# Row combinations on VectorE, normalising on ScalarE, transfers three units ahead, and output weights from precombined taps

### Which function is being tuned?

```python
def block(x):                                   # x: (2, 128, 128, 96), float32
    x = x + attention(gn(x))                    # gn: 32 groups of 3 channels, over all positions
    return x + motif(gn(x))

def attention(x):
    qkv = conv1x1(x, w_qkv) + b_qkv             # 96 -> 288
    qkv = depthwise3x3(qkv, w_dw) + b_dw
    q, k, v = split(qkv)                        # 4 heads of 24 channels, over 16384 positions
    q, k = q / norm(q), k / norm(k)             # norms over the positions
    attn = softmax(q @ k.T * temperature)       # 24 x 24 for each head
    return conv1x1(attn @ v, w_out) + b_out
```

### What was edited?

The row combinations move from GpSimd to VectorE. Normalising moves from VectorE to ScalarE and is cut in two: z is only centred, and the reciprocal deviation is multiplied in where the high and the low part are taken. High parts, low parts and transfers run three units ahead of the convolution instead of two. The copy from xa to xb is issued on ScalarE's queue. The output weights come from products with v weights that are already combined over the rows of taps, 14 with the two for the output bias instead of 18 with sums behind them; they are split bank by bank straight from PSUM, and their transfers go out on two queues.

```diff
...
+            pool.wait_ge(wv_out, 1)
+            nc.gpsimd.tensor_tensor(wv_sum[:], wv_t[:, 0:3, :], wv_t[:, 6:9, :], ALU.add).then_inc(lined, 1)
+            nc.gpsimd.tensor_copy(k["wv_u"][:, 0:3, :], wv_t[:, 0:3, :])
+            nc.gpsimd.tensor_copy(k["wv_u"][:, 9:12, :], wv_t[:, 6:9, :])
+            pool.wait_ge(lined, 4)
+            nc.gpsimd.tensor_tensor(k["wv_u"][:, 3:6, :], wv_sum[:], wv_t[:, 3:6, :], ALU.add)
+            nc.gpsimd.tensor_tensor(k["wv_u"][:, 6:9, :], wv_sum[:], wv_t[:, 3:6, :], ALU.subtract)
...
-            for j in range(2 * KK):
-                at = 2 * C + HH * (j // KK)
+            for j in range(KK):
                 last = nc.tensor.transpose(ps_wv[:, j // 5, (j % 5) * CV:(j % 5) * CV + CV],
-                                           w_full[:, j % KK, at:at + HH], k["ident"][0:CV, 0:CV])
+                                           w_full[:, j, 2 * C:3 * C], k["ident"][0:CV, 0:CV])
             last.then_inc(turned, 1)
...
-    MOVES = 6
+    MOVES = 5
+    AHEAD = 3
...
+        WF_SCALE = (WSCALE, 0.5 * WSCALE, 0.5 * WSCALE, WSCALE)
+        wf_bank = lambda i: (ps_w[:, i, :] if i < 2 else ps[1][:, i - 2, :])
+        wf_at = lambda i: wf_bank(i)[0:CV, 0:3 * C].rearrange("p (t o) -> p t o", o=C)
+        by_dx = lambda t, lines, dx: t[lines].rearrange("p (a b) o -> p a b o", b=3)[:, :, dx, :]
...
-                sp.dma_start(flat(xb, u)[0:C], flat(xa, u)[0:C]).then_inc(done, 16)
...
-            load_rows(4)
-            spread(0)
-            load_rows(5)
-            spread(1)
+            for u in range(AHEAD):
+                load_rows(4 + u)
+                spread(u)
             for u in range(UNITS):
-                if u + 6 < UNITS:
-                    load_rows(u + 6)
-                if u + 2 < UNITS:
-                    spread(u + 2)
+                if u + 4 + AHEAD < UNITS:
+                    load_rows(u + 4 + AHEAD)
+                if u + AHEAD < UNITS:
+                    spread(u + AHEAD)
                 if u < UNITS - SLOTS:
                     save(u)
-            sp.wait_ge(wf_split, 1)
-            stack_weights(sp, wf_hi, wf_lo, wfa, wfb, wfc, wf_in, wfc_in)
+            sp.wait_ge(att_act, 7)
+            sp.dma_start(wfa[0:C], wf_hi[0:C]).then_inc(wf_in, 16)
+            sp.dma_start(wfa[C:P], wf_hi[0:32]).then_inc(wf_in, 16)
+            sp.dma_start(wfb[C:P], wf_hi[32:64]).then_inc(wf_in, 16)
+            for dx in range(3):
+                sp.dma_start(wfc[32 * dx:32 * dx + 32], by_dx(wf_hi, slice(64, C), dx)).then_inc(wfc_in, 16)
...
-            def v_terms(u, which):
-
-                at, out = 4 * (u % 4), vt[0:C, u % 2].rearrange("p (j i) x -> p i j x", i=4)
-                row = lambda d: z[:, at + d:at + d + 3:2, :]
-                if 0 in which:
-                    pool.wait_ge(normed, u + 2)
-                    if u >= 2:
-                        pool.wait_ge(lo_done, u - 1)
-                for i, (p_, q_, op) in enumerate(V_TERMS):
-                    if i in which:
-                        last = nc.gpsimd.tensor_tensor(out[:, i], row(p_), row(q_), op)
-                if 3 in which:
-                    last.then_inc(v_made, 1)
...
-            pool.wait_ge(padded, 1)
-            v_terms(1, range(4))
-            v_terms(2, range(4))
             for n in range(PAIRS):
                 even_sum(n)
-                if n // 2 + 3 < UNITS:
-                    v_terms(n // 2 + 3, (0, 1) if n % 2 == 0 else (2, 3))
...
-            def scaled(rows, src):
-                return nc.vector.tensor_scalar(z[:, rows, :].rearrange("p r x -> p (r x)"), src, mom_t[:, 0:1],
-                                               mom_t[:, 1:2], ALU.subtract, ALU.mult)
-
-            def norm(u):
-                dve.wait_ge(turned, u + 2)
-                if u >= 4:
-                    dve.wait_ge(v_made, u - 3)
-                s, at = u % 2, 4 * (u % 4) + 2
-                n = 3 if u == UNITS - 1 else 4
-                if n == 3:
-                    nc.vector.memset(z[:, at + 3, :], 0.0)
-                if u % 4 == 3 and n == 4:
-                    scaled(slice(0, 2), ps_w[0:C, s, 2 * W:4 * W])
-                scaled(slice(at, at + n), ps_w[0:C, s, 0:n * W]).then_inc(normed, 1)
-
-            def first_terms():
-
-                dve.wait_ge(normed, 2)
-                out = vt[0:C, 0].rearrange("p (j i) x -> p i j x", i=4)
+            def v_terms(u, which=range(4)):
+
+                at, out = 4 * (u % 4), vt[:, u % 2].rearrange("p (j i) x -> p i j x", i=4)
+                row = lambda d: z[:, at + d:at + d + 3:2, :]
+                if 0 in which:
+                    if u == UNITS - 1:
+                        nc.vector.memset(z[:, at + 5, :], 0.0).then_inc(padded, 1)
+                        dve.wait_ge(padded, 2)
+                    dve.wait_ge(normed, u + 2)
+                    if u >= 2:
+                        dve.wait_ge(hi_done, u - 1)
+                        dve.wait_ge(lo_done, u - 1)
                 for i, (p_, q_, op) in enumerate(V_TERMS):
-                    last = nc.vector.tensor_tensor(out[:, i], z[:, p_:p_ + 3:2, :], z[:, q_:q_ + 3:2, :], op)
-                last.then_inc(v0_made, 1)
+                    if i in which:
+                        last = nc.vector.tensor_tensor(out[:, i], row(p_), row(q_), op)
+                if 3 in which:
+                    last.then_inc(v_made, 1)
 
             def low_part(u):
                 dve.wait_ge(hi_done, u + 1)
                 if u >= 3:
                     dve.wait_ge(parts_in[u % 3], 16 * MOVES * (u // 3))
-                nc.vector.tensor_tensor(low[:, u % 3, :, 1:W + 1], vt[0:C, u % 2], xa[0:C, u % SLOTS, :, 1:W + 1],
-                                        ALU.subtract).then_inc(lo_done, 1)
+                nc.vector.scalar_tensor_tensor(low[:, u % 3, :, 1:W + 1], vt[:, u % 2], mom_t[:, 1:2],
+                                               xa[0:C, u % SLOTS, :, 1:W + 1], ALU.mult, ALU.subtract
+                                               ).then_inc(lo_done, 1)
 
             def rows_out(n):
                 s = n % 2
@@ -595,23 +593,22 @@
                 nc.vector.tensor_tensor(qk[:, n % 4, :, C2:2 * C2], y[:, n % 2], qk[:, n % 4, :, 0:C2], ALU.subtract
                                         ).then_inc(qk_lo, 1)
 
-            dve.wait_ge(turned, 1)
-            scaled(slice(1, 2), ps_w[0:C, 1, 0:W]).then_inc(normed, 1)
-            norm(0)
-            first_terms()
-            norm(1)
-            low_part(0)
-            norm(2)
-            low_part(1)
-            norm(3)
+            v_terms(0)
+            v_terms(1)
+            for u in range(AHEAD):
+                low_part(u)
+                if u + 2 < AHEAD + 1:
+                    v_terms(u + 2)
             for u in range(UNITS):
                 rows_out(2 * u)
-                if u + 4 < UNITS:
-                    norm(u + 4)
+                if u + 1 + AHEAD < UNITS:
+                    v_terms(u + 1 + AHEAD, (0, 1))
                 qk_low(2 * u)
                 rows_out(2 * u + 1)
-                if u + 2 < UNITS:
-                    low_part(u + 2)
+                if u + AHEAD < UNITS:
+                    low_part(u + AHEAD)
+                if u + 1 + AHEAD < UNITS:
+                    v_terms(u + 1 + AHEAD, (2, 3))
                 qk_low(2 * u + 1)
...
-            c.then_wait(nc.vector.tensor_tensor(wf[C:CV, 4, :], wf[C:CV, 4, :], k["b_out"][C:CV, :], ALU.add))
-            c.then_wait(nc.vector.tensor_tensor(wf_sum[:, :], wf[:, 0:3, :], wf[:, 6:9, :], ALU.add))
-            nc.vector.tensor_tensor(wf_mid[:, 0:3], wf_sum[:, :], wf[:, 3:6, :], ALU.add)
-            c.then_wait(nc.vector.tensor_tensor(wf_mid[:, 3:6], wf_sum[:, :], wf[:, 3:6, :], ALU.subtract))
-            dve.sem_inc(att, 1)
-            dve.wait_ge(att_act, 5)
-            nc.vector.scalar_tensor_tensor(wf_lo[:, 0:3], wf[:, 0:3], WSCALE, wf_hi[:, 0:3], ALU.mult, ALU.subtract)
-            nc.vector.scalar_tensor_tensor(wf_lo[:, 9:12], wf[:, 6:9], WSCALE, wf_hi[:, 9:12], ALU.mult, ALU.subtract)
-            dve.wait_ge(att_act, 6)
-            nc.vector.scalar_tensor_tensor(wf_lo[:, 3:9], wf_mid[:, :], 0.5 * WSCALE,
-                                           wf_hi[:, 3:9], ALU.mult, ALU.subtract).then_inc(wf_split, 1)
+            for i in range(4):
+                dve.wait_ge(att_act, 4 + i)
+                nc.vector.scalar_tensor_tensor(wf_lo[:, 3 * i:3 * i + 3, :], wf_at(i), WF_SCALE[i],
+                                               wf_hi[:, 3 * i:3 * i + 3, :], ALU.mult, ALU.subtract
+                                               ).then_inc(wf_split, 1)
...
+                nc.scalar.activation(xa[0:C, u % SLOTS, :, 1:W + 1], vt[:, u % 2], ACT.Identity, scale=mom_t[:, 1:2]
+                                     ).then_inc(hi_done, 1)
+
+            def duplicate(u):
+                act.wait_ge(hi_done, u + 1)
```

(151 more changed lines are left out.)

21 lines of the change are left out of this document (5 added, 16 removed).

### What did one profiled run look like?

One profiled execution on the slowest core, in us unless ns is written; L12 is line 12 of the kernel. 1 busy time (PEld: TensorE's weight loads), 2 busy tenths in 40 slices (PEclk: granted clock), 3 DMA queues, 4 the chain that ended last, 5 costly groups with the idle time before them and its releaser, 6 DMA issues. The chain is left out here.

```text
span 1671.3 us, 33479 instructions
## 1 busy us (share of the span) xinstructions
PE 1322.0 (79%) x13426; PEld 1065.9 (64%) x13426; DVE 1191.6 (71%) x1899; ACT 806.0 (48%) x837; POOL 554.8 (33%) x607
## 2 busy tenths in 40 slices
PE   0688887598599588988958878876968986988988
PEld 0587786598588344554537778775958973454554
DVE  8676776256784489989966776752565336999998
ACT  0243443111353288878823333431115516878886
POOL 1576775055231111020026675741533203021100
PEclk9999999599799799999979999996988987999999
DMA  6355532095124363462125656312930307263411
GB/s 211 85 172 180 169 100 65 19 292 175 76 78 190 130 220 103 144 195 70 49 88 161 186 175 193 105 52 83 311 130 2 153 2 264 97 225 101 146 63 53
DMA packets 81791, 222.01 MB, mean 133 GB/s; under 512 B 16529, under 2 KB 20723, under 8 KB 78467
## 3 DMA queue, kind: packets, MB, share of 16 engines
q1 hardware_dynamic: 77028, 192.37, 36.4%
q0 software_dynamic: 4608, 27.49, 5.0%
HBM read 101.98 MB, written 67.04 MB: 101 GB/s over the span
## 5 line engine op out<-in xcount | busy, mean ns | idle before, releaser
L1462 PE MATMUL acc<-rnd,ident 128*128 128x376 f32 x1152 | 403.4, 495 | 24.6 <-ACT rnd L1445 24.6
L782 PE MATMUL ps_a<-wa,xa 128*128 128x192 f16 x1536 | 310.2, 254 | 88.4 <-DMA xc<-low 84.7
L1462 PEld LDWEIGHTS acc<-rnd,ident 128*128 128x128 f32 x1152 | 222.8, 197 | 151.6 <-ACT rnd L1445 26.0
L782 PE MATMUL ps_a<-wb,xb 128*128 128x192 f16 x1536 | 308.9, 253 | 0.0
L1440 ACT ACTIVATE rnd_m<-prod,plus_round,scale 128x1504 f32<-128x1504 f32 x144 | 235.9, 1638 | 103.6 <-DVE prod L1289 94.2
L1289 DVE TENSOR_TENSOR prod<-fc,near 128x1504 f32<-128x1504 f32 x144 | 247.3, 1717 | 44.9 <-DMA near<-near 26.7
L1389 DVE SCALAR_TENSOR_TENSOR over<-prod,scale,rnd 128x1504 bf16<-128x1504 f32 x144 | 255.7, 1777 | 2.0 <-PE acc L1466 1.9
L509 POOL TENSOR_TENSOR vt<-z 96x256 f32<-96x256 f32 x248 | 242.5, 998 | 20.3 <-DVE z L549 20.3
L1445 ACT ACTIVATE rnd<-rnd_m,minus_round 128x1504 f32<-128x1504 f32 x144 | 223.1, 1550 | 26.6 <-PE acc L1466 21.4
L782 PEld LDWEIGHTS ps_a<-wa,xa 128*128 128x128 f16 x1536 | 155.5, 101 | 99.6 <-DMA xc<-low 92.7
L782 PE MATMUL ps_a<-wfa,xa 128*128 128x96 f16 x1536 | 160.5, 209 | 17.8 <-DMA wfb<-qk 15.4
(11 more groups left out here) (248 smaller groups left out, 2300.2 us busy)
## 6 DMA issues: line engine op xcount, KB each, us to landing
xb<-xa SPq DMA_DIRECT2D x64, 195.0 KB, 2.5
x_planes<-img SPq DMA_DIRECT2D x8, 1536.0 KB, 6.7
f_planes<-img SPq DMA_DIRECT2D x8, 1536.0 KB, 14.4
fc<-f_planes SPq DMA_DIRECT2D x16, 768.0 KB, 7.9
x1c<-x_planes SPq DMA_DIRECT2D x16, 768.0 KB, 7.5
out<-x1c SPq DMA_DIRECT2D x16, 768.0 KB, 4.4
v_a<-xa SPq DMA_DIRECT2D x40, 260.0 KB, 2.3
v_b<-xb SPq DMA_DIRECT2D x40, 260.0 KB, 2.5
```

The costliest lines, as they stand in the source:

```text
L782: mm = lambda a, w, first, end: nc.tensor.matmul(out(i), a, w, start=first and not opened, stop=end and not opened, skip_group_check=opened)
L1462: nc.tensor.matmul(o(m), k["ident"][:, :], rnd[:, n % RNDS, BR * m:BR * m + BR, :], start=False, stop=False, skip_group_check=True)
```

### How long did it take before?

| what | value |
| --- | --- |
| median of 3 runs | 1677.99 us (1673.77 to 1678.24) |
| the profiled execution: time, span | 1673.04 us, 1671.3 us |
| busy: TensorE, VectorE, ScalarE, GpSimd | 79%, 71%, 48%, 33% |
| mean granted TensorE clock | 0.922 of full speed |
| first convolution, batch 0: first and last matmul start | 60.9 us, 303 us |
| first convolution, batch 1: first and last matmul start | 876.4 us, 1128.7 us |
| join, batch 0: to the first matmul of the output convolution | 303 us to 325.8 us |
| 61 to 304 us, GpSimd: combinations (L509), even sums (L517) | 115.2 us, 49.0 us busy |
| 61 to 304 us, VectorE waits for GpSimd's even sum (L588 <- L517) | 25.4 us, 47 times |

### What did the forecast say?

The prediction took the split-plane transfer chain to bound the first convolutions, with VectorE the next limit; about 50 us saved there plus 12 us in the joins, together 62 us, gave 1616 us, range 1588 to 1646.

### Faster or slower?

Change in run time: -3.2%.

The changed kernel takes 1623.25 us at the median of 4 runs (1618.46 to 1630.75) against 1678.12 us before; the ratio is 0.968, with a 95% interval from 0.963 to 0.973. The profiled execution has a span of 1616.7 us, 54.6 us less than before. One later execution of the kernel before, of 1699.51 us, fell into a slower state of the chip and is left out of every comparison.

What follows compares the result with a forecast made beforehand.

Steps and rivals of the forecast that it cites:

- about 50 us for the first convolutions: First convolutions of both batches: 1.0 us saved on each of 64 units, less a longer filling of the pipeline.
- the lead of the transfers: First convolutions: three units ahead give the transfer chain one pitch more; most of 84.7 us of split-plane waits go.
- The size in batch 0: First convolution of batch 0, 243 us long: pitch falls from about 7.5 to 6.5 us, less a longer filling.
- VectorE as the next limit: First convolutions after the change: VectorE needs 5.8 us a unit against TensorE's 6.0, so it limits next.
- the forecast of a slower kernel: First convolutions: VectorE's new 1.66 us a unit adds in full, pitch 7.8 us, time 1690 us; slower 0.05.
- The 5.5 us that the prediction gives for GpSimd's work: First convolutions: GpSimd's work on a unit before the change, of which it keeps 1.5 us.
- The size in batch 1: First convolution of batch 1, taken as 248 us: same pitch gain, from about 7.5 to 6.5 us a unit.
- the step that failed: First convolutions: only part of the 15.8 us of input-row waits stays, as row loads queue behind spreads and saves.
- GpSimd's relief: First convolutions: GpSimd keeps 1.5 of 5.5 us a unit; stretching of VectorE's low halves (0.55 median, 1.65 most) mostly vanishes.
- The join: Behind each first convolution: fourteen products in four groups, no sums, two transfer queues save about 6 us a batch, 12 in all.
- The clock: TensorE: a lower granted clock under denser matmuls could take 10 us of the gain.

### Why was the prediction right in its total and wrong in some of its parts?

The forecast was 1616 us, between 1588 and 1646 us, faster; measured were 1623 us. It was added up from about 50 us for the first convolutions of the two batches together and 12 us for the joins behind them. The convolutions gave 40 us and the joins 11 us. That the first of these sums came so near is luck in part: one batch gave 14 us more than its half and the other 24 us less. Another 4 us came from stretches whose code was not changed.

**The main cause: the lead of the transfers, right.** The prediction said that the stage is limited by a chain (convolution of a unit, addition of its halves, low part, six transfers of 0.6 us of issuing, landing) that must close within the lead, and that one more unit of lead takes most of the waits away. Such a chain is called a ring below, and its length is the number of units of lead. TensorE's waits for the planes fell from 84.7 to 3.6 us. With this lead alone put into the kernel before it took 1620.2 us, as fast as the whole change (1623.25 us); with the lead alone taken back out of the changed kernel it took 1656.96 us. The gain came from the lead. Its worth depends on what stands around it: 56 us in the kernel before (1676.63 us beside that run), 34 us in the changed kernel. The other parts of the change gave 20 us without the lead, 11 us of it in the joins, and nothing that can be told from noise with it. That one transfer of six left the queue did not show: with the lead taken out, batch 0 took 242.3 us, against 241.8 us before the change.

**The size in batch 0, too low.** I expected about 25 us for each batch, from a pitch (the time for one unit) that falls from 7.5 to 6.5 us, less some 7 us in each for a longer filling of the pipeline. The convolution of batch 0 fell by 38.7 us, from 241.8 to 203.1 us, 6.35 us a unit; it had been 7.56. The filling cost next to nothing: the first matmul came 1.1 us earlier than before in batch 0, and 1.8 us later in batch 1, counted from its first turned row. The prediction named VectorE as the next limit, with 5.8 us a unit. It did not become one of any weight: it was busy 171.9 of the 203.1 us, 5.4 us a unit, and TensorE waited for its y 9.8 us there. Nor were the combinations added in full to its work, as the forecast of a slower kernel had it: normalising left it, and its busy time in that stage went from 167.2 to 171.9 us. (The 5.5 us that the prediction gives for GpSimd's work on a unit are 5.1 us by its rows, 115.2 and 49.0 us over 32 units.)

**The size in batch 1, far too high: the step that failed.** I let part of the 15.8 us of waits for input rows stay, and credited batch 1 with the same gain as batch 0; I also took it as 248 us long where it was 252.2. It gained 1.5 us (252.2 to 250.7). TensorE's waits for the planes went from 36.8 us in that stage to none, but its waits for rows grew from 10.4 to 41.5 us (from 15.8 to 49.5 us over the span). The load of a unit's rows stands in one queue behind the five transfers of low parts and the three saves of another unit, so it cannot be issued before VectorE has made that low part: the queue waited 86.8 us for low parts in this stage, and a row load was issued 5.0 us after the first transfer behind such a wait. The turns moved one unit ahead together with everything else, so the rows still lead their use by the same two units. The change lengthened the ring of the transfers to three units and left the ring of the row loads at two. Both rings held batch 1 to nearly the same time: the kernel before with only the transfers' ring lengthened took 247.6 us there, and with only that of the row loads 246.1 us, 7.7 us a unit in both. So the waits for rows looked small before: the waits for the planes hid them. Issuing the row loads one unit earlier in the changed kernel, with the same transfers in the same queue, brought batch 1 from 250.7 to 204.2 us and the whole to 1576.07 us. The same earlier loads in the kernel before gave 1671.01 us in one run, hardly anything, since the other ring still held: TensorE's waits for planes grew from 84.7 to 93.6 us. Crowded transfers are not needed as a cause: with the loads earlier, 177 GB/s moved in that stage against 144, a load landed 3.5 us after its issue against 3.7, and TensorE did not wait for rows there at all. Before the change a load had landed after 2.8 us; these 0.9 us less stand against waits of 3 us on average, and their share was not tested by itself.

**The moves between the engines, expected to relieve, worth nothing.** The prediction counted on GpSimd's relief to shorten VectorE's low halves of y. Against the kernel before, the longest fell from 1.65 to 0.95 us, while the median stayed (559 and 557 ns). The Trainium skill, page GPSIMD Engine Reference, section Specifications, says that GpSimd shares its interfaces to SBUF with VectorE, with contention for VectorE instructions that have two SBUF inputs. The trace agrees: with the combinations left on GpSimd and three units ahead the low half took 740 ns at the median and 1651 ns at most, and 557 and 948 ns with them on VectorE. But the relief saved no time. With both leads and all moves undone, the convolutions took 197.5 and 201.9 us, against 204.7 and 204.2 us with the moves; 9.5 us in favour of the old division of work. With them the joins took 23.7 and 23.0 us against 29.1 and 28.9, 11.3 us in favour of the new join, and the totals were 1578.54 and 1576.07 us. So the join pays for the moves. Why the new division is 2 to 7 us a batch longer is only partly shown. With the moves VectorE waited 17.3 us in each batch for GpSimd's even sums, and 2.7 us without them; TensorE waited 9.9 and 9.8 us for VectorE's y, and 6.8 and 7.4 us without them. In batch 0 the first matmul also starts 2.1 us earlier (59.8 against 61.9 us). Which of the moves brings this was not taken apart.

**The join, right.** Forecast about 6 us a batch, measured 6.2 and 5.2 us. The products are nearly as long (5.9 against 6.2 us) but are rounded group by group, and the wait behind them fell from 7.7 to 4.2 us. The first unit of the output convolution behind that took 3.8 us in batch 0 instead of 6.0; 1.35 us of this had been a wait for the last weights. How much the groups, the sums that are gone and the second queue each give was not tested.

**Code that was not changed moved by 4 us.** Between the two batches the unchanged stages took 527.6 us before and 521.5 after, and the last unchanged stretch went 2.2 us the other way. The first of these goes with the lead: it took 526.2 to 527.6 us in the three kernels whose transfers run two units ahead, and 521.5 to 524.5 us in the five with three. What links them is not shown.

**The clock, wrong in sign.** I warned that denser matmuls could be granted a lower clock. In batch 0 the stage got denser and its granted clock rose from 0.97 to 0.99; in batch 1, with 14 waits for rows of 3 us on average, it fell from 0.95 to 0.92, and with the rows in time it was 0.99. Soon behind a wait of 3.79 us the matmuls started 0.16 us apart instead of 0.08, the lower level of 1.2 GHz. TensorE was busy 205.4 us in that stage against 190.4 us with the loads earlier, so some 15 us of the 46.5 us that the late rows cost were slow matmuls, and not waiting. With the rows in time 9 us of waits for VectorE's y came back. The Trainium skill, page Perfetto Trace Analysis, section Matmul Optimizations, says that TensorE scales its power with its utilisation, so that matmuls should run back to back in batches. The granted clock of these stretches, 0.92 with the waits and 0.99 without, agrees with it.

### What carries over to other kernels?

Where each unit's work is prepared ahead, write down every chain that must close within the lead (copies, loads, saves, buffers coming free) and its length in units, as each is a ring with a period of its own. Lengthen all the rings that share a queue or an engine, since the longest wait hides the next: here one more unit of lead for the transfers alone took the kernel from 1677 to 1620 us, and one more for the row loads on top of it to 1579 us, while the row loads alone gave 1671 us. Moving work off a slow engine is worth what it takes from the ring that binds, not what it takes from the engine's busy time; try the longer lead alone first.

### What did the runs show of the hardware?

A wait costs more than its length: soon behind a wait of 3.79 us the matmuls of 192 columns ran at the half clock, 0.16 us apart instead of 0.08, and in the stage with 14 such waits TensorE was busy 205.4 us for the work that took 190.4 us without them. The one queue issued a transfer every 0.5 to 0.75 us, so eight transfers ahead of a row load put it 5.0 us behind the first of them, more than the 3.7 us that a load took to land at the median.
